# A down product fed with three bf16 parts, and two up tiles moved in front of it

## The chip, the cores and the metric

The kernel runs on one core of a Trainium2 chip. The metric is the device time of one execution in microseconds. Before the change it is 1221.09 us (median of 3 runs, 1220.27 to 1224.02).

## What is computed

The input x is 4 batches of 512 rows by 256 columns, all float32. A layer norm gives xn. Two branches read xn:

```python
s = attention(xn)          # gated delta rule over 16 heads, 4 key/value heads, with a causal conv and an output norm
x1 = xn @ quantize(w1).T   # 256 -> 704; quantize: clip(round(w / mean|w|), -1, 1)
x2 = xn @ quantize(w2).T
hidden = sigmoid(x1) * x2
g = silu(hidden @ quantize(w3).T)   # 704 -> 256
out = x + s * g
```

The weights of the feed-forward branch are ternary after quantizing: -1, 0 or 1.

## The kernel before, in words

The program has a small opening block (layer norm, transposes), a long block for the attention branch, and a last block for most of the feed-forward branch. The engines meet at the end of each block: nothing of the next one starts before all engines are through.

**The attention block** runs 16 groups (4 batches by 4 key/value heads). Each engine has an order of stages written out by hand (`ORDER`, lines 76 to 89), and `bodies` (line 126) unrolls it over the groups; the final body, behind the last group, holds only the stages in `BACK`: scaling of the outputs (`FS`, ScalarE), transposing them (`OT`, TensorE, gated by VectorE), and the output product with its addition (`OUT`). The feed-forward branch starts inside this block. `ternary` (line 974) makes the ternary weights on VectorE. `split` (line 414) makes GpSimd cut xn into three bf16 parts, high, middle and low, one 128-row half of a batch at a time: four of the eight halves in the attention block, the other four at the start of the last block (line 1153). The up tiles of batch 0 are spread among the last stages through `last=`: TensorE runs tiles 0, 1, 2 ahead of `OT0`, 3 ahead of `OT1`, 4 ahead of `OUT0`, 5 ahead of `OUT1` (`first_ups`, line 613); ScalarE and VectorE have `first_tanhs` (line 755) and `first_hiddens` (line 995), whose tiles 4 and 5 come after everything else of the block.

**An up tile** m (0 to 5; 6 x 128 covers the 704 hidden rows) of batch b is `up` (line 339): for each of w1 and w2, 2 x 3 bf16 matmuls of 512 columns, weights as the stationary operand and the parts of xn as the moving one, into banks 3 and 4 (w1, by turns) and 6 and 7 (w2). `up_tanh` (line 351) on ScalarE makes tanh of the first, `hidden` (line 356) on VectorE adds one and multiplies by the second, into `hid[m]`, float32, 128 x 512 columns. Tile m waits for hidden tile m - 2 to have read its bank; tile 0 waits for hidden tile 5 of the batch before (`b * FM + (m or 1)`, the semaphore starting at 1).

**The down product** of batch b is `down` (line 1198): four column blocks c of 128 rows of x, each 6 matmuls (one for each hidden tile) of 256 columns into bank 0 or 1, with `hid[m]` as stationary operand and the float32 ternary weights `w3[m]` as moving one. Block 0 waits for each hidden tile in turn; block c waits for the gating of block c - 2 to have read its bank. `down_tanh` (line 1183, ScalarE) and `gated` (line 1163, VectorE) follow for each block: two products with tanh and with the attention's output `acc`, then the addition of x. SP (line 1142) reloads x for block c, waits for the addition of that block, stores the result, then issues the reload of the next: the reload of block 0 of a batch goes ahead, those of blocks 1 to 3 come behind the addition of the block before.

**The last block** loops over three turns. In each, every engine works in program order on `down(b)`, then on the six up tiles of batch b + 1; the last down product stands behind the loop. VectorE therefore starts on hidden tile 0 of the next batch only after the gating of block 3.

```python
with pe.Fori(0, NB - 1) as b:
    down(b)
    for m in range(FM):
        up(pe, b + 1, m)
down(NB - 1)
```

Of the kernel before, what the change touches and what calls it, by code (L numbers as in the profile page):

```python
# [18 lines left out]
BF16 = mybir.dt.bfloat16  # L19
I32 = mybir.dt.int32  # L20
ALU = mybir.AluOpType
# [146 lines left out]
def attention_kernel(nc, x, wa, cw, bgk, wo, onw, w1t, w2t, w3t, cst, rows, diag, tri_d, out):  # L168
    ctx = ExitStack()
    with ctx:  # L170
# [159 lines left out]
        w12 = [SG[0][:, j * KD * FP // 2:(j + 1) * KD * FP // 2].bitcast(BF16).rearrange("p (k f) -> p k f", k=KD) for j in range(2)]  # L330
        parts = [t[:, :].bitcast(BF16).rearrange("p (k t) -> p k t", k=KD) for t in (QT[0], BP[0], PT[0])]
        sums, thr, nthr = sqr[0][:, 0:6], sqr[0][:, 16:19], sqr[0][:, 32:35]
        hid = [t[:, j * SEQ:(j + 1) * SEQ] for t in (QT[1], PT[1]) for j in range(3)]
        f_w, f_sum, f_q, f_lo = (sem(x) for x in ("ffn_w_loaded", "abs_sums", "ternary_steps", "split_low"))
        f_up, f_th, f_hid, f_dn = (sem(x) for x in ("up_ready", "up_tanh", "hidden_ready", "down_ready"))

# [17 lines left out]
            act.activation(th[m % 2][:, :], banks[3 + m % 2][:, :], ACT.Tanh, scale=0.5).then_inc(f_th, 1)  # L354

        def hidden(dve, b, m):
            dve.wait_ge(f_th, b * FM + m + 1)  # L357
            dve.wait_ge(f_dn, b * NC + 1)  # L358
            dve.scalar_tensor_tensor(hid[m], th[m % 2][:, :], 1.0, banks[6 + m % 2][:, :],  # L359
                                     ALU.add, ALU.mult).then_inc(f_hid, 1)  # L360


        C = {name: Count(sem(name), per) for name, per in dict(
# [68 lines left out]
        with nc.Block() as block:  # L432
# [197 lines left out]
            def _(act):  # L630
# [124 lines left out]
                def first_tanhs(*ms):  # L755
                    if ms[0] == 0:
                        wait(act, C["gate"], NI - 1, HG)
                    for m in ms:
                        up_tanh(act, 0, m)

                bodies(act, "act", dict(
                    P=conv_start, H=silu_tanh, G=gate_tanh, TK=k_rows, TV=v_rows, E=decay,
# [1 line left out]
                       before=dict(P0=softplus, H0=decays),  # L764
                       last=dict(FS0=lambda: first_tanhs(0, 1), FS2=lambda: first_tanhs(2), FS3=lambda: first_tanhs(3)))
                first_tanhs(4, 5)

            @block.vector
            def _(dve):
# [202 lines left out]
                def ternary(j):  # L972
                    def go():
                        if j < 2:
                            todo = [(w12[j][:, :, 0:F], raw[j].rearrange("p (k f) -> p k f", k=KD),
                                     taps4[:, 0:KD * F].rearrange("p (k f) -> p k f", k=KD), P)]
                        else:
                            todo = [(t[0:r, 0:w], t[0:r, 0:w], taps4[0:r, i * SEQ:i * SEQ + w], r) for i, (t, r, w) in enumerate(
                                ((KT[0], P, SEQ), (Kn[0], P, SEQ), (Vn[0], P, D)))]
                            todo.append((w3[5][0:FR], w3[5][0:FR], taps4[0:FR, 3 * SEQ:3 * SEQ + D], FR))  # L980
                            dve.memset(w3[5][FR:P], 0.0).then_inc(f_q, 1)
                        done = 2 + 2 * j + (j == 2)
                        dve.wait_ge(f_q, done)
                        for i, (dst, src, low, r) in enumerate(todo):
                            dve.tensor_scalar(low, src, nthr[0:r, j:j + 1], None, ALU.is_lt).then_inc(f_q, 1)
                            dve.wait_ge(f_q, done + 1 + 2 * i)
                            dve.scalar_tensor_tensor(dst, src, thr[0:r, j:j + 1], low, ALU.is_gt, ALU.subtract).then_inc(f_q, 1)
                    return go
# [6 lines left out]
                def first_hiddens(*ms):  # L995
                    if ms[0] == 0:
                        ternary(2)()
                    for m in ms:
                        hidden(dve, 0, m)

                dve.sem_inc(f_hid, 1)
                bodies(dve, "dve", dict(
# [2 lines left out]
                       before=dict(Ca0=log_sigmoids, Cc0=decays, Ca1=row_splits), after=ffn,  # L1005
                       last=dict(OT0=lambda: first_hiddens(0, 1), OT1=lambda: first_hiddens(2), OUT0=lambda: first_hiddens(3)))
                first_hiddens(4, 5)

            @block.gpsimd
            def _(pool):  # L1010
# [126 lines left out]
        with nc.Block() as block:  # L1137
# [21 lines left out]
            def _(dve):  # L1159
# [13 lines left out]
                        dve.tensor_tensor(fin[c % 2], ug[c % 2], xin[c % 2], ALU.add).then_inc(f_fin, 1)  # L1173

                with dve.Fori(0, NB - 1) as b:
                    gated(b)
                    for m in range(FM):
                        hidden(dve, b + 1, m)
                gated(NB - 1)

            @block.scalar
            def _(act):
                def down_tanh(b):
                    for c in range(NC):
                        t = b * NC + c
                        act.wait_ge(f_dn, t + 2)
                        act.wait_ge(f_ug, 2 * t - 1 if c > 0 else 2 * t + 1)
                        act.activation(tg[c % 2], banks[c % 2][:, 0:D], ACT.Tanh, scale=0.25).then_inc(f_tg, 1)  # L1188

                with act.Fori(0, NB - 1) as b:  # L1190
                    down_tanh(b)
                    for m in range(FM):
                        up_tanh(act, b + 1, m)
                down_tanh(NB - 1)

            @block.tensor
            def _(pe):
                def down(b):
                    for c in range(NC):
                        t = b * NC + c  # L1200
                        pe.wait_ge(f_ug, 2 * t + 1 if c == 0 else 2 * t - 1)
                        for m in range(FM):
                            if c == 0:
                                pe.wait_ge(f_hid, b * FM + m + 2)
                            mm = pe.matmul(banks[c % 2][:, 0:D], hid[m][:, c * P:(c + 1) * P], w3[m],  # L1205
                                           start=(m == 0), stop=(m == FM - 1))
                        mm.then_inc(f_dn, 1)

                with pe.Fori(0, NB - 1) as b:
                    down(b)  # L1210
                    for m in range(FM):
                        up(pe, b + 1, m)
                down(NB - 1)

# [54 lines left out]
```

## Time and profile before

| what | value |
|---|---|
| median of 3 runs | 1221.09 us (1220.27 to 1224.02) |
| profiled execution, its own time | 1215.87 us |
| its span, first to last instruction | 1214.1 us |
| TensorE matmul busy | 93% of the span |
| VectorE busy | 67% |
| GpSimd busy | 54% |
| ScalarE busy | 50% |
| mean granted TensorE clock | 0.983 |
| last block | about 1118.6 to the end, 95 us |

The time of an execution includes what lies around the span. Busy time of TensorE is a sum over overlapping matmuls: a matmul's record holds its way through the array as well, so the distance between the starts of neighbours, and not the mean length of one, is what one costs in a stream. The granted clock is a share of full speed: 1.00 is 2.4 GHz, 0.5 is 1.2 GHz. In the text, SP is the engine that issues the DMAs of x. In the timeline, the brackets hold the idle time of the engine before the row and what ended it.

### The profile page before, as it was taken

What the parts mean: (1) busy time and instruction counts of PE and PEld (TensorE: products, weight loads), DVE (VectorE), ACT (ScalarE), POOL (GpSimd) and SP (SyncE); (2) the same over time, 40 slices, a digit from 0 to 9 for tenths busy, and PEclk for the clock granted to TensorE, in tenths of its full rate; (3) what the DMA queues carried; (4) which work ended last, traced back from release to release, by engine and by line L of the source; (5) the groups of instructions that cost most, each with busy time, mean ns of one, the idle gap of its engine ahead of it and who ended that gap; (6) DMA issues with size and microseconds to landing.
All of it is one profiled execution on the core that took longest, in us unless ns stands there. A gap on an engine that the chain in (4) does not pass through costs nothing. (4 is left out here: it accounts for less than half of the span.)

```text
span 1214.1 us, 21087 instructions
## 1 busy us (share of the span) xinstructions
PE 1124.1 (93%) x7010; PEld 800.6 (66%) x7010; DVE 815.0 (67%) x1622; ACT 610.1 (50%) x1253; POOL 652.5 (54%) x1279
## 2 busy tenths in 40 slices
PE   3765889999999999999999999999999999788998
PEld 2533657676767676767676767777776767675665
DVE  6554667686868685859595959585958686564433
ACT  1434556565656564747473737474747474422111
POOL 5064656465656656565657474838383838442400
PEclk9788999999999999999999999999999999989999
DMA  3121212222122222222222222121312120300111
GB/s 109 53 53 45 53 46 54 63 54 63 54 63 53 63 54 62 54 63 54 63 53 55 62 53 63 48 68 32 71 41 71 40 68 29 96 18 5 44 43 48
DMA packets 99094, 66.23 MB, mean 55 GB/s; under 512 B 76528, under 2 KB 84016, under 8 KB 98992
## 3 DMA queue, kind: packets, MB, share of 16 engines
q1 hardware_dynamic: 87643, 44.01, 13.8%
q10 hardware_dynamic: 11349, 20.93, 6.0%
q8 instruction: 55, 0.90, 0.3%
q14 instruction: 47, 0.39, 0.1%
HBM read 54.03 MB, written 10.88 MB: 53 GB/s over the span
## 5 line engine op out<-in xcount | busy, mean ns | idle before, releaser
L441 PE MATMUL bank<-xnT,wt 128*128 128x512 f32 x640 | 311.8, 611 | 16.9 <-ACT gr L688 12.3
L1030 POOL TENSOR_TENSOR blkt<-blkU,blkB 128x126 f32<-128x126 f32 (+22 forms) x496 | 209.5, 422 | 49.1 <-DMA blkB<-diag 11.5
L777 DVE SCALAR_TENSOR_TENSOR taps<-taps,cwt 128x511 f32<-128x511 f32 (+2 forms) x288 | 223.2, 788 | 8.7 <-ACT taps L637 4.2
L1033 POOL TENSOR_TENSOR blkU<-blkU,blkt 128x126 f32<-128x126 f32 (+22 forms) x496 | 199.8, 403 | 38.9
L441 PEld LDWEIGHTS bank<-xnT,wt 128*128 128x128 f32 x640 | 115.8, 195 | 124.7 <-issue 104.2
L504 PE MATMUL bank<-wot,OT 128*128 128x256 f32 x512 | 121.0, 379 | 0.2 <-DVE acc L912 0.2
L1066 POOL TENSOR_TENSOR Kh<-Kn,wk 128x512 f32<-128x512 f32 x48 | 52.2, 1088 | 109.2 <-PE bank L589 109.2
L504 PEld LDWEIGHTS bank<-wot,OT 128*128 128x128 f32 x512 | 93.7, 190 | 17.8 <-issue 7.6
L710 ACT ACTIVATE RY<-bank,rk 128x512 f32<-128x512 f32 x64 | 43.8, 684 | 118.1 <-PE bank L565 117.6
L1059 POOL TENSOR_TENSOR fo<-fx,nhalf 128x16 f32<-128x16 f32 x16 | 48.0, 2999 | 92.0 <-DVE fx L900 92.0
L659 ACT ACTIVATE th<-bank 128x512 f32<-128x512 f32 x64 | 38.2, 597 | 113.1 <-PE bank L441 113.1
L579 PE MATMUL bank<-RY,PT 128*128 128x128 f32 x512 | 92.1, 277 | 0.0
L736 ACT ACTIVATE OB<-OB,fo 128x128 f32<-128x128 f32 x256 | 81.2, 389 | 16.7 <-POOL fo L1059 16.6
L800 DVE SCALAR_TENSOR_TENSOR SG<-th,bank 128x512 f32<-128x512 f32 x64 | 43.9, 686 | 63.4 <-ACT th L659 61.9
L870 DVE SCALAR_TENSOR_TENSOR RY<-bank,eG,Vn 128x128 f32<-128x128 f32 x192 | 54.1, 345 | 41.4 <-PE bank L554 41.4
L1016 POOL TENSOR_TENSOR QT<-QT,gr 128x512 f32<-128x512 f32 x48 | 61.0, 1270 | 33.9 <-ACT gr L688 33.9
L886 DVE SCALAR_TENSOR_TENSOR S<-S,dec,bank 128x128 f32<-128x128 f32 x128 | 35.9, 344 | 63.3 <-PE bank L589 54.4
L577 PE MATMUL bank<-S,QT 128*128 128x128 f32 x384 | 75.6, 279 | 2.3 <-ACT RY L710 2.3
L649 ACT ACTIVATE th<-taps 128x512 f32<-128x512 f32 x96 | 60.6, 632 | 32.2 <-DVE taps L777 31.8
L579 PEld LDWEIGHTS bank<-RY,PT 128*128 128x128 f32 x512 | 74.9, 194 | 0.0
L636 ACT COPY taps<-bank 128x512 f32<-128x512 f32 x96 | 55.8, 581 | 36.7 <-PE bank L441 33.0
L1041 POOL TENSOR_SCALAR ku<-kx 128x4 f32<-128x4 f32 x16 | 3.7, 232 | 130.7 <-DVE kx L806 130.7
(184 smaller groups left out, 2268.5 us busy)
## 6 DMA issues: line engine op xcount, KB each, us to landing
wt<-in_wa ACTq DMA_DIRECT2D x31, 512.0 KB, 3.6
wot<-in_wo SPq DMA_DIRECT2D x16, 512.0 KB, 3.6
blkB<-diag SPq DMA_DIRECT2D x16, 512.0 KB, 4.0
diag<-BP SPq DMA_DIRECT2D x64, 64.0 KB, 2.0
blkU<-in_cst SPq DMA_DIRECT2D x16, 256.0 KB, 2.7
tri_d<-blkU SPq DMA_DIRECT2D x16, 256.0 KB, 2.0
U<-tri_d SPq DMA_DIRECT2D x128, 32.0 KB, 2.8
wt<-in_wa ACTq DMA_DIRECT2D x15, 256.0 KB, 2.7
```

What stands on the lines that cost most here:

```text
L441: mm = pe.matmul(bank(name)[:, :], wt[:, t if t < 6 else t - 4, kk, :], xnT[:, kk, bass.ds((n // NG) * SEQ, SEQ)], start=(kk == 0), stop=( ...
L504: mm = pe.matmul(bank(f"OUT{c}")[:, 0:D], OT[c % 2][:, h * P:(h + 1) * P], wot[:, h, :], start=(h == 0), stop=(h == HG - 1))
L577: pe.matmul(bO[:, h * P:(h + 1) * P], heads(QT[p], c)[:, h, :], S[:, h * P:(h + 1) * P], start=True, stop=False)
L579: mm = pe.matmul(bO[:, h * P:(h + 1) * P], heads(PT[p], c)[:, h, :], RY[:, h * P:(h + 1) * P], start=(c == 0), stop=True)
L636: act.copy(xr[t % 2][:, :], bank(f"P{t}")[:, :])
L649: act.activation(th[t % 2][:, :], cacc[t % 2][:, :], ACT.Tanh, scale=0.5).then_inc(C["th"].sem, 1)
L736: last = act.activation(o, o, ACT.Identity, scale=fo[:, 4 * c + h:4 * c + h + 1])
L777: dve.scalar_tensor_tensor(a[:, d:SEQ], b[:, 0:SEQ - d], cwt[:, t, 3 - d:4 - d], a[:, d:SEQ], ALU.mult, ALU.add).then_inc(C["conv"].sem, 1)
L870: last = dve.scalar_tensor_tensor(RY[:, h * P:(h + 1) * P], bO[:, h * P:(h + 1) * P], eG[:, n * 16 + j:n * 16 + j + 1], Vn[p][:, c * P:(c ...
L1016: pool.tensor_tensor(q, q, gr[:, :], ALU.mult).then_inc(C["qt"].sem, 1)
L1030: pool.tensor_tensor(t, col, row, ALU.mult).then_inc(sub.sem, 1)
L1033: pool.tensor_tensor(u, u, t, ALU.subtract).then_inc(sub.sem, 1)
```

## The change

Each hidden tile is written as float32 into one of three buffers `hf`, and then cut into three bf16 parts `hp[0..2][m]`: ScalarE copies the high part, VectorE subtracts it (the first rest stays in `hf`), ScalarE copies the middle part, VectorE subtracts that into the low part. On ScalarE that is `upper_parts(m)` (high copy of tile m, middle copy of tile m - 1), on VectorE `lower_parts(m)` (first rest of tile m, low part of tile m - 1). They are called one tile late: `upper_parts(m - 1)` behind `up_tanh(m)`, `lower_parts(m - 1)` behind `hidden(m)`. The down product takes three bf16 matmuls where it took one float32 one, with the ternary weights `w3b` in bf16 (laid into `T32`), and waits for the low part of each tile, `f_r1`. A hidden tile waits for the low part of the tile three before it; a high copy waits for the down product of the batch before, since the parts have one buffer each. In the last block, up tiles 0 and 1 of batch b + 1, with their tanh and hidden operations, stand in front of the down product of batch b on all three engines; the parts of tile 0 are made behind the gating.

The core of the diff:

```diff
-        hid = [t[:, j * SEQ:(j + 1) * SEQ] for t in (QT[1], PT[1]) for j in range(3)]
+        tiles = [t[:, j * SEQ // 2:(j + 1) * SEQ // 2].bitcast(BF16) for t, k in ((QT[1], 8), (PT[1], 8), (BP[1], 2)) for j in range(k)]
+        hp = [tiles[FM * a:FM * (a + 1)] for a in range(3)]
+        hf = [BP[1][:, SEQ * (j + 1):SEQ * (j + 2)] for j in range(3)]
+        w3b = T32[:, 0:FM * D // 2].bitcast(BF16)
...
         def hidden(dve, b, m):
-            dve.wait_ge(f_th, b * FM + m + 1)
-            dve.wait_ge(f_dn, b * NC + 1)
-            dve.scalar_tensor_tensor(hid[m], th[m % 2][:, :], 1.0, banks[6 + m % 2][:, :],
+            t = b * FM + m
+            dve.wait_ge(f_th, t + 1)
+            if not isinstance(t, int) or t > 2:
+                dve.wait_ge(f_r1, t - 2)
+            dve.scalar_tensor_tensor(hf[m % 3], th[m % 2][:, :], 1.0, banks[6 + m % 2][:, :],
                                      ALU.add, ALU.mult).then_inc(f_hid, 1)
+
+        def upper_parts(act, b, m):
+            if m < FM:
+                act.wait_ge(f_hid, b * FM + m + 2)
+                act.wait_ge(f_dn, b * NC + 1)
+                act.copy(hp[0][m], hf[m % 3]).then_inc(f_h0, 1)
+            if m >= 1:
+                act.wait_ge(f_r0, b * FM + m)
+                act.copy(hp[1][m - 1], hf[(m - 1) % 3]).then_inc(f_h1, 1)
+
+        def lower_parts(dve, b, m):
+            if m < FM:
+                dve.wait_ge(f_h0, b * FM + m + 1)
+                dve.tensor_tensor(hf[m % 3], hf[m % 3], hp[0][m], ALU.subtract).then_inc(f_r0, 1)
+            if m >= 1:
+                dve.wait_ge(f_h1, b * FM + m)
+                dve.tensor_tensor(hp[2][m - 1], hf[(m - 1) % 3], hp[1][m - 1], ALU.subtract).then_inc(f_r1, 1)
...
                     for m in ms:
                         up_tanh(act, 0, m)
+                        if m:
+                            upper_parts(act, 0, m - 1)
...
                 first_tanhs(4, 5)
+                upper_parts(act, 0, FM - 1)
+                upper_parts(act, 0, FM)
...
                     for m in ms:
                         hidden(dve, 0, m)
+                        if m:
+                            lower_parts(dve, 0, m - 1)
...
                 first_hiddens(4, 5)
+                lower_parts(dve, 0, FM - 1)
+                lower_parts(dve, 0, FM)
...
                 with dve.Fori(0, NB - 1) as b:
+                    hidden(dve, b + 1, 0)
+                    hidden(dve, b + 1, 1)
                     gated(b)
-                    for m in range(FM):
+                    lower_parts(dve, b + 1, 0)
+                    for m in range(2, FM):
                         hidden(dve, b + 1, m)
+                        lower_parts(dve, b + 1, m - 1)
+                    lower_parts(dve, b + 1, FM - 1)
+                    lower_parts(dve, b + 1, FM)
                 gated(NB - 1)
...
                 with act.Fori(0, NB - 1) as b:
+                    up_tanh(act, b + 1, 0)
+                    up_tanh(act, b + 1, 1)
                     down_tanh(b)
-                    for m in range(FM):
+                    upper_parts(act, b + 1, 0)
+                    for m in range(2, FM):
                         up_tanh(act, b + 1, m)
+                        upper_parts(act, b + 1, m - 1)
+                    upper_parts(act, b + 1, FM - 1)
+                    upper_parts(act, b + 1, FM)
                 down_tanh(NB - 1)
...
                             if c == 0:
-                                pe.wait_ge(f_hid, b * FM + m + 2)
-                            mm = pe.matmul(banks[c % 2][:, 0:D], hid[m][:, c * P:(c + 1) * P], w3[m],
-                                           start=(m == 0), stop=(m == FM - 1))
+                                pe.wait_ge(f_r1, b * FM + m + 1)
+                            for a in range(3):
+                                mm = pe.matmul(banks[c % 2][:, 0:D], hp[a][m][:, c * P:(c + 1) * P], w3b[:, m * D:(m + 1) * D],
+                                               start=(m == 0 and a == 0), stop=(m == FM - 1 and a == 2))
                         mm.then_inc(f_dn, 1)
 
                 with pe.Fori(0, NB - 1) as b:
+                    up(pe, b + 1, 0)
+                    up(pe, b + 1, 1)
                     down(b)
-                    for m in range(FM):
+                    for m in range(2, FM):
                         up(pe, b + 1, m)
                 down(NB - 1)
```

The ternary step for w3 keeps its instructions and writes its result into `w3b` as bf16 where it wrote it back in place.

## Rows read from the trace of the kernel before

**Rows 1.** Head of the page: span, then busy time (share) and instructions of each engine.

```profile
span 1214.1 us, 21087 instructions
PE 1124.1 (93%) x7010; PEld 800.6 (66%) x7010; DVE 815.0 (67%) x1622; ACT 610.1 (50%) x1253; POOL 652.5 (54%) x1279
```

**Rows 2.** Chain that ended last, last block: start us, us, what.

```profile
1146.39 10.36 PE bank L1205 x48
...
1156.75 15.54 PE bank L346 x72
```

**Rows 3.** bf16 matmuls of 256 columns: timeline of TensorE (start us, us, what); group by form.

```profile
614.91 0.83 PE L478 MATMUL bank<-GX,HX 128*128 128x256 bf16 x6
...
L478 PE MATMUL bank<-GX,HX 128*128 128x256 bf16 x128 | 19.4, 274 | 1.4 <-DVE gr L813 0.9 <-ACT taps L637 0.5
```

**Rows 4.** Groups by line and form: busy us, mean ns, idle before; VectorE, then ScalarE.

```profile
L777 DVE SCALAR_TENSOR_TENSOR taps<-taps,cwt 128x510 f32<-128x510 f32 x96 | 82.3, 857 | 2.3
...
L954 DVE TENSOR_TENSOR BP<-BP 128x512 f32<-128x512 f32 x1 | 0.7, 693 | 0.0
...
L956 DVE CAST BP<-BP 128x512 bf16<-128x512 f32 x1 | 0.4, 426 | 0.0
...
L730 ACT ACTIVATE o<-OB 128x512 f32<-128x512 f32 x64 | 40.0, 626 | 3.6 <-DVE so L892 2.2
```

**Rows 5.** End of the first block: timeline of VectorE, then of TensorE.

```profile
1116.74 0.42 DVE L912 TENSOR_TENSOR acc<-bank,acc 128x256 f32<-128x256 f32 x1 [1.30 <-PE bank L504]
1117.09 1.28 DVE L359 SCALAR_TENSOR_TENSOR PT<-th,bank 128x512 f32<-128x512 f32 x2
...
1119.04 1.12 PE L1205 MATMUL bank<-KT,QT 128*128 128x256 f32 x4 [2.33 <-DVEq L1161]
```

**Rows 6.** Last outputs of the first block: timeline of ScalarE, VectorE, TensorE.

```profile
1095.62 2.43 ACT L736 ACTIVATE OB<-OB,fo 128x128 f32<-128x128 f32 x8
...
1096.38 1.27 DVE L359 SCALAR_TENSOR_TENSOR QT<-th,bank 128x512 f32<-128x512 f32 x2
...
1099.71 0.60 PE L496 MATMUL bank<-cs,OB 128*128 128x128 f32 x4
```

**Rows 7.** Gating of batches 0 and 1 (VectorE), the last split (GpSimd), in the timeline.

```profile
1123.63 0.54 DVE L1173 TENSOR_TENSOR gr<-OT,VT 128x256 f32<-128x256 f32 x1 [0.21 <-DVE OT L1169]
...
1134.54 0.66 DVE L1173 TENSOR_TENSOR gr<-OT,VT 128x256 f32<-128x256 f32 x1 [1.31 <-DMA VT<-in_x]
...
1150.71 0.42 DVE L1173 TENSOR_TENSOR gr<-OT,VT 128x256 f32<-128x256 f32 x1 [0.20 <-DVE OT L1169]
...
1159.93 0.42 DVE L1173 TENSOR_TENSOR gr<-OT,VT 128x256 f32<-128x256 f32 x1 [1.64 <-DMA VT<-in_x]
...
1136.28 0.61 POOL L426 CAST PT<-xnT 128x512 bf16<-128x512 f32 x1
```

**Rows 8.** From an up tile to its hidden tile: timeline of TensorE, ScalarE, VectorE.

```profile
1195.44 0.38 PE L346 MATMUL bank<-QT,SG 128*128 x1
...
1195.64 0.60 ACT L354 ACTIVATE th<-bank 128x512 f32<-128x512 f32 x1 [1.99 <-PE bank L346]
...
1196.27 0.69 DVE L359 SCALAR_TENSOR_TENSOR PT<-th,bank 128x512 f32<-128x512 f32 x1 [1.90 <-ACT th L354]
```

**Rows 9.** Timeline of TensorE; stretches: us, busy by engine, granted clock (PEclk), DMA, GB/s.

```profile
52.78 1.11 PE L459 MATMUL bank<-cs,KT 128*128 128x128 f32 x4 [4.76 <-DVE KT L795]
...
52.00:53.00 1.00, 0.22 (x1) 0.22 (x2) 1.00 (x3) 0.00 (x0) 0.00 (x0) 0.62 0.48 155
...
55.00:56.00 1.00, 1.00 (x3) 0.32 (x1) 0.68 (x2) 1.00 (x4) 0.58 (x2) 0.67 0.09 19
...
1080.00:1083.00 3.00, 1.13 (x2) 0.30 (x2) 2.38 (x8) 0.00 (x1) 0.00 (x0) 1.00 0.00 0
1083.00:1086.00 3.00, 2.08 (x8) 1.78 (x8) 2.66 (x3) 0.69 (x1) 0.00 (x0) 0.51 0.00 0
...
1089.00:1090.00 1.00, 1.00 (x6) 0.72 (x6) 0.00 (x0) 0.15 (x1) 0.00 (x0) 0.55 0.00 0
```

More of the change, by code:

```diff
@@ L332, in attention_kernel @@
         sums, thr, nthr = sqr[0][:, 0:6], sqr[0][:, 16:19], sqr[0][:, 32:35]
-        hid = [t[:, j * SEQ:(j + 1) * SEQ] for t in (QT[1], PT[1]) for j in range(3)]
+        tiles = [t[:, j * SEQ // 2:(j + 1) * SEQ // 2].bitcast(BF16) for t, k in ((QT[1], 8), (PT[1], 8), (BP[1], 2)) for j in range(k)]
+        hp = [tiles[FM * a:FM * (a + 1)] for a in range(3)]
+        hf = [BP[1][:, SEQ * (j + 1):SEQ * (j + 2)] for j in range(3)]
+        w3b = T32[:, 0:FM * D // 2].bitcast(BF16)
+        f_h0, f_r0, f_h1, f_r1 = (sem(x) for x in ("hidden_high", "first_rest", "hidden_middle", "hidden_low"))
         f_w, f_sum, f_q, f_lo = (sem(x) for x in ("ffn_w_loaded", "abs_sums", "ternary_steps", "split_low"))
@@ L977, in go @@
                         else:
-                            todo = [(t[0:r, 0:w], t[0:r, 0:w], taps4[0:r, i * SEQ:i * SEQ + w], r) for i, (t, r, w) in enumerate(
+                            todo = [(w3b[0:r, i * SEQ:i * SEQ + w], t[0:r, 0:w], taps4[0:r, i * SEQ:i * SEQ + w], r) for i, (t, r, w) in enumerate(
                                 ((KT[0], P, SEQ), (Kn[0], P, SEQ), (Vn[0], P, D)))]
-                            todo.append((w3[5][0:FR], w3[5][0:FR], taps4[0:FR, 3 * SEQ:3 * SEQ + D], FR))
-                            dve.memset(w3[5][FR:P], 0.0).then_inc(f_q, 1)
+                            todo.append((w3b[0:FR, (FM - 1) * D:FM * D], w3[5][0:FR], taps4[0:FR, 3 * SEQ:3 * SEQ + D], FR))
+                            dve.memset(w3b[FR:P, (FM - 1) * D:FM * D], 0.0).then_inc(f_q, 1)
                         done = 2 + 2 * j + (j == 2)
```

## The prediction

> **What bounds the kernel now.** I read the page's head, the chain that ended last, then the timelines of single engines around the two places that the diff touches. TensorE is busy for 93% of the span [rows 1]: look for what the change does to the work on TensorE, and for where it makes TensorE wait. The chain shows the last stage as one unbroken run of TensorE: a down product of one batch takes 10.36 us for 48 matmul instructions (24 products of two instructions each, 216 ns apart), an up product 15.54 us for 72, also 216 ns apart, so a whole turn takes 25.90 us (1146.39 to 1172.29) and one up tile, 12 of its instructions, 2.59 us [rows 2]. Behind the last down product stands no TensorE but the gating of four column blocks, paced by the reload of x: the additions of one batch start at 1150.71 and 1159.93, 9.22 us for three steps, and the last one waited 1.64 us for the DMA [rows 7]. The profiled execution took 1215.87 us around a span of 1214.1, which is 5.2 us under the median of the runs shown (1221.09). I work out a difference in this execution and lay it on that median.
>
> **The matmuls.** 24 products of two instructions become 24 x 3 bf16 ones of 256 columns. Six such, each with other weights, span 0.83 us with the last one's tail in it: (0.83 - 0.27) / 5 = 0.11 us apiece [rows 3]. I take 0.109, half the 216 ns of 512 columns plus a little: 72 x 0.109 = 7.85 us, a gain of 2.51 us per batch, 10.0 us for four, and one column block falls from 2.59 to 1.96 us. Bounds: 0.098 (the weight load, if it alone set the pace) to 0.128. The Trainium skill (TensorE: Matmul & The Clock Gate, "Back-to-back issue gap") gives 131 ns for 512 columns and 81 ns for 128 in a sustained stream; the trace has 216 ns for 512, so it does not agree. By that rule, midway by columns, a down product would take about 7.0 us, and the sum would be some 3 us lower.
>
> **The parts.** Each hidden tile now needs, behind tanh (ScalarE) and the product (VectorE), two copies on ScalarE and two subtractions on VectorE: high copy, first rest, middle copy, low part. A subtraction is like the 0.693 us of line 954; below it a one-input cast takes 0.426, above it a product of three inputs 0.857. A copy of 128x512 out of SBUF is like line 730's 0.626; I take 0.61, since the same width from a bank takes 0.60 [rows 4, 8]. Per up tile VectorE has 0.69 x 3 = 2.1 us and ScalarE 1.8 us, against 2.59 us of TensorE: neither becomes the bound in mid-stream. What counts is each place where TensorE runs out of other work. There are four.
>
> **1. The end of the first block.** VectorE comes to the last two hidden tiles only after the last output addition, at 1117.09, and is through at 1118.37. TensorE, idle since 1116.7, starts the next block at 1119.04 [rows 5]. Now VectorE does nine operations there: two hidden tiles and seven subtractions, because tile 3's are queued behind hidden tile 4. At 0.64 us from start to start, the first rest of tile 5 begins six operations on (1120.93) and ends at 1121.62; ScalarE copies until 1122.28, VectorE subtracts until 1123.02. The block ends **4.7 us later** (1123.02 against 1118.37). All engines meet there, so nothing hides it.
>
> TensorE's idle time grows from 2.3 to 7.0 us, and its clock will not survive that. Rows: after 4.76 us of idleness the granted clock was 0.5 (1.2 GHz) from about 52.4 to 55.3; after three us with 1.13 us of work in them it was there from 1083.1 to 1089.9 [rows 9]. So 3.0 to 6.8 us at half speed, of which continuous work loses half, less where TensorE was idle: 1.3 to 3.4 us. I take **2.0**, nearer to the first, which had one long gap and dense work behind it. The Trainium skill (the same page, Part 1) says that the throttled state is the default and activity lifts it; the rows agree.
>
> Ahead of that, in the last outputs of the first block, I cost the new copies and subtractions at nothing. ScalarE must now wait for hidden tile 0 (1097.05) and copy before it scales the first output blocks. It would scale block 0 until 1098.9 and block 1 until 1100.2, while TensorE wants the first at 1099.71 [rows 6]. The cover is 0.8 us of TensorE's own up tiles; were it gone, the loss would be what the scaling is late. The bf16 ternary weights cost what the f32 ones did: same instructions, same columns.
>
> **2. The first turn of the last block.** The up tiles 0 and 1 go ahead of the down product on all three engines. The order before: TensorE from 1119.04 to 1146.39 (27.35 us), with 1.4 us lost to hidden tile 0 behind the gating. New, from TensorE's start S: clock 2.0, two up tiles 5.18, column block 1.96, then 2.54 us to the end of the first addition (1124.17 - 1121.63 before) gives S + 11.7. The other three additions took 11.03 us there, with GpSimd splitting until 1136.89, and 9.22 us without [rows 7]; about two thirds of them now fall into GpSimd's time, so 10.2: S + 21.9. Behind them VectorE has the first rest of tile 0, then hidden tile 2, on which TensorE's up tile 4 waits: S + 23.2. Two more tiles end at S + 28.4, **1.05 us more** than before, the clock's 2.0 included.
>
> **3. The next two turns.** At the start of a turn TensorE's up tile 0 now follows up tile 5 at once and wants its bank back from hidden tile 5. From the end of a tile's issue slot (1195.44) tanh starts at 1195.64 and the hidden tile is done at 1196.96, so 1.56 us of waiting with the release [rows 8]; before, the down product lay in that gap. Counted from the down product's start: first addition done at 1.96 + 2.15 = 4.11, the last at 13.33, hidden tile 2 at 14.58, TensorE on at 14.62, where up tiles 2 and 3 were through at 7.85 + 5.18 = 13.03: another 1.6 us, from the x reloads, which a faster down product doesn't shorten. A turn is 14.62 + 5.18 + 1.56 + 5.18 = 26.54 us against 25.90: **0.64 us more, twice**. SP's queue itself is unchanged, two DMAs per column block.
>
> **4. The last down product.** It has no up tiles ahead. The low part of tile 5 is done 4.84 us after the tile's slot (hidden tile 5 starts at 0.83, the first rest of tile 5 three operations later at 2.75 and ends at 3.44; copy until 4.10, subtraction until 4.84), plus three matmuls: column block 0 is through after 5.2 us, before after 2.59: **2.6 us more**. After it the gating by x reloads, 3.07 us a step, is as before; matmuls at 1.96 us a block are no bound.
>
> **Sum.** 4.7 + 1.05 + 2 x 0.64 + 2.6 = 9.6 us, 0.8% slower: 1230.7 us.
>
> **Rivals.**
> A second drop of the clock (0.18): in the last 5 us before the final down product TensorE has few matmuls, as in 1080 to 1083, where the clock fell soon after [rows 9]. If column blocks 1 to 3 run at half speed, they take 3 x 3.92 us instead of fitting under the x reloads, and the end comes 11.8 + 2.1 = 13.9 us after block 0 instead of 11.4: 2.5 us, and with 3.4 us at the seam in place of 2.0 the sum is 13.5: 1234.6. It decides where the idle gaps before the last product are long enough. The Trainium skill, the same page, says that idle time between bursts of matmuls sends the clock back.
> Cheap parts (0.10): subtractions at 0.43 us. That takes 1.5 us from the seam, 1.1 from the last tile and 0.3 from each turn, 3.5 in all; with the x reloads undisturbed (1.0 less) and 1.3 us for the clock (0.7 less) the sum is 4.4: 1225.5. The row of line 954 speaks against it, the same operation on the same types.
> Everything covered (0.04, the other side): only TensorE's own work decides. It needs each tile's parts done before TensorE runs out of other matmuls, that is within 5.2 us, the two up tiles in front; 4.84 is under that. Then the four products gain 10.0 us, the last tile gives back 2.6: 1213.7. For it: the parts of mid-stream do fit. Against it: at the seam no up tile can run before the engines have met, and the bank of up tile 0 and the x reloads wait on VectorE, not on parts.
> That the product isn't shortened by splitting (0.02): 0.128 us a matmul cost 9.2 us a product, and the sum grows by about 1.1.
>
> **Chances and range.** The forecast has 0.66. 0.3%, 3.7 us, is about what a measurement can tell from no change. Faster by more takes the fourth case: 0.04. Within it takes cheap parts, most of that case once the clock or the matmuls are mild too: 0.08. Slower takes the rest: 0.88. For the range: subtractions between the bounds are worth -3.5 to +3, the clock -0.7 to +1.4, matmuls -0.6 to +1.1, the reloads about 1 each way; taken together not all at their ends, 1225.0 to 1237.0, which takes in the second clock drop and about half of cheap parts.
>
> **What would show it.** Right: down matmuls 0.109 us apart; the last vector operation of the first block near 1123 and TensorE at 0.5 clock behind it; a gap of 1.5 us before up tile 0 and one like it before up tile 4 in each turn; the last product's column block 0 about 5.2 us after the last up tile. Wrong: no gap at tile 4 (then x reloads overlap better), a low part that takes under 0.5 us, or a lasting lower clock.

## The result, and the profile after

The changed kernel takes 1231.70 us (median of 6 runs, 1229.99 to 1234.41), the kernel before 1220.94 in the same comparison (1220.27 to 1224.02). The ratio is 1.0084, 95% interval 1.0069 to 1.0099: 0.8% slower, 8 to 12 us. One execution of the kernel before (1599 us, granted clock 0.70) and one of a variant further below (1510 us, 0.73) are left out of all ratios, since no other execution of this study was near them.

The head of the page after (span, then busy time and instructions of each engine):

```profile
span 1228.2 us, 21359 instructions
PE 1119.4 (91%) x7066; PEld 797.3 (65%) x7106; DVE 844.2 (69%) x1670; ACT 635.8 (52%) x1301; POOL 654.3 (53%) x1279
```

TensorE's busy time is smaller than before [rows 1], its share of the span too: the product got cheaper and the time grew, so waits were added. The profiled execution of the changed kernel is 14.1 us longer in its span than the one of the kernel before, more than the medians show. Where the excess lies is read first. One instruction of GpSimd, which waits for the first keys, stands at 55.34 before and here in the timeline of after:

```profile
59.02 0.23 POOL L1073 TENSOR_SCALAR ku<-kx 128x4 f32<-128x4 f32 x1 [41.80 <-DVE kx L834]
```

3.7 us of the 14.1 are there before anything of the change has run. The stretch from 42 to 60 us shows what they are, first in the kernel before (us, busy time of PE, PEld, DVE, ACT, POOL with their counts, granted clock, DMA share, GB/s), then in the changed one:

```profile
42.00:60.00 18.00, 11.00 (x43) 6.05 (x42) 13.79 (x34) 10.93 (x21) 2.60 (x7) 0.91 0.13 38
```

```profile
42.00:60.00 18.00, 11.98 (x27) 5.46 (x25) 12.41 (x28) 10.46 (x18) 0.90 (x2) 0.69 0.13 38
```

The granted clock is 0.91 in one and 0.69 in the other, for the same instructions. The runs below show both kinds of opening in kernels with and without the parts (mean clock from 30 to 60 us 0.77 in the kernel before and in the one with the parts only, 0.62 in the changed one and in the one with the order only), so this is a difference between executions and not an effect of the change. I therefore use a second measure beside the medians: the distance from the start of the last output addition of the first block (1116.74 before, 1120.78 after) to the start of the last addition of x (1211.49 and 1225.66). It is 94.75 us before and 104.88 after: **10.1 us** for all that the change does, where the forecast had 9.6. It leaves out whatever differs ahead of the last output addition.

**The end of the first block**, VectorE's timeline of after (start us, us, what; it answers to [rows 5]):

```profile
1120.78 0.42 DVE L940 TENSOR_TENSOR acc<-bank,acc 128x256 f32<-128x256 f32 x1 [1.30 <-PE bank L528]
1121.12 0.68 DVE L365 SCALAR_TENSOR_TENSOR BP<-th,bank 128x512 f32<-128x512 f32 x1
1121.72 0.68 DVE L380 TENSOR_TENSOR BP<-BP,QT 128x512 f32<-128x512 f32 x1
...
1124.92 0.68 DVE L380 TENSOR_TENSOR BP<-BP,QT 128x512 f32<-128x512 f32 x1
1125.52 1.46 DVE L383 TENSOR_TENSOR BP<-BP,PT 128x512 bf16<-128x512 f32 x2
```

Two hidden tiles and seven subtractions follow the last addition, and end at 1126.98: 5.86 us from the first hidden tile's start, against 1.28 before. Note that a row with x2 merges two subtractions, of which the second began only when its copy was there. TensorE's timeline, then busy times and granted clock of two stretches (columns as above):

```profile
1128.17 0.63 PE L350 MATMUL bank<-BP,SG 128*128 x1 [7.42 <-POOL QT L450]
```

```profile
1118.00:1126.00 8.00, 2.74 (x13) 2.08 (x11) 5.53 (x10) 2.80 (x5) 0.00 (x0) 0.93 0.00 1
1126.00:1132.00 6.00, 3.83 (x10) 1.65 (x12) 0.90 (x2) 0.26 (x1) 4.43 (x6) 0.53 0.07 22
```

The bracket says 7.42 us idle; one record is missing ahead of this row (23 matmuls of a tile instead of 24), so TensorE starts 0.43 us earlier, at 1127.74. The granted clock is 0.53 of full speed from 1126 to 1132: TensorE comes out of 7.0 us of idleness (1120.74 to 1127.74) and runs about ten of the first up tile's twelve matmuls at 1.2 GHz, 0.43 us apart in place of 0.22.

**A turn**, the chain that ended last of after (start us, us, what):

```profile
1150.75 5.37 PE bank L350 x24
1156.14 0.61 ACT th L358
1156.77 0.70 DVE BP L365
...
1157.82 5.13 PE bank L350 x23
1162.95 1.98 PE bank L1250 x18
...
1176.16 0.69 DVE BP L380
1176.84 0.61 DVE BP L365
1177.50 5.37 PE bank L350 x24
```

Before, the chain was TensorE from end to end [rows 2]. Now it leaves TensorE twice in a turn: at 1156.14 for tanh and hidden tile 5 (up tile 0 wants their bank), and after column block 0 at 1164.93 for the gating with its reloads, which ends in a subtraction and hidden tile 2 (1176.84) ahead of up tile 4 at 1177.50. Up tile 4 starts at 1150.75, 1177.50 and 1204.21: turns of 26.75 and 26.71 us, 25.90 before.

**The last tile**, the same chain:

```profile
1204.21 5.37 PE bank L350 x24
1209.60 0.61 ACT th L358
...
1213.40 0.70 DVE BP L383
1214.15 0.83 PE bank L1250 x3
1215.01 0.39 ACT Kh L1226
```

From the last up tile's slot end (1204.21 + 5.18 = 1209.39) to the tanh of column block 0 it is 5.62 us; before, 2.79 (1198.03 to 1200.82). TensorE's clock had fallen once more by then: with the columns as above, the granted clock, third from the end, is 0.50.

```profile
1214.00:1217.00 3.00, 2.88 (x15) 2.04 (x15) 1.37 (x4) 0.38 (x1) 0.00 (x0) 0.50 0.02 5
```

### The profile page after: what moved, and what is told of

Read it like the earlier page. It is cut to its first block and busy times, and to the rows that moved or that the text cites. A ratio compares the mean times of both kernels' runs of the same rounds, so it can differ in the third digit from the quotient of the medians.

```text
span 1228.2 us, 21359 instructions
## 1 busy us (share of the span) xinstructions
PE 1119.4 (91%) x7066; PEld 797.3 (65%) x7106; DVE 844.2 (69%) x1670; ACT 635.8 (52%) x1301; POOL 654.3 (53%) x1279
## 5 line engine op out<-in xcount | busy, mean ns | idle before, releaser
L1062 POOL TENSOR_TENSOR blkt<-blkU,blkB 128x126 f32<-128x126 f32 (+22 forms) x496 | 206.4, 416 | 48.9 <-DMA blkB<-diag 11.2
L1065 POOL TENSOR_TENSOR blkU<-blkU,blkt 128x126 f32<-128x126 f32 (+22 forms) x496 | 204.8, 413 | 38.9
```

The lines of the kernel that those rows point to most:

```text
L1062: pool.tensor_tensor(t, col, row, ALU.mult).then_inc(sub.sem, 1)
L1065: pool.tensor_tensor(u, u, t, ALU.subtract).then_inc(sub.sem, 1)
```

## Experiments

All are compared with the kernel before on the same chip; "beside the changed kernel" is the difference of the ratios times 1220.5 us, and the distance is the one defined above.

| kernel | ratio to before (95% interval) | beside before | distance, us |
|---|---|---|---|
| changed kernel | 1.0084 (1.0069, 1.0099) | +10.3 | 104.9 |
| parts only | 1.0102 (1.0078, 1.0126) | +12.4 | 108.9 |
| order only | 1.0023 (1.0005, 1.0040) | +2.8 | 96.8 |
| bank of tile 4 | 1.0053 (1.0037, 1.0069) | +6.5 | 102.0 |
| parts in the gaps | 1.0019 (1.0001, 1.0037) | +2.3 | 99.4 |
| four reload buffers | 0.9996 (0.9982, 1.0010) | -0.5 | 94.6 |
| all three | 0.9919 (0.9897, 0.9942) | -9.9 | 85.4 |
| before, four reload buffers | 0.9976 (0.9959, 0.9992) | -2.9 | 92.0 |
| high part only | 1.0076 (1.0053, 1.0100) | +9.3 | 105.7 |
| filled seam | 1.0097 (1.0080, 1.0115) | +11.8 | 103.6 |
| all three, two blocks at once | 0.9934 (0.9915, 0.9954) | -8.1 | 85.0 |
| before, four buffers and gaps | 0.9971 (0.9955, 0.9988) | -3.5 | 90.8 |

The theory is the prediction's: the change pays by VectorE's chain and the clock at the end of the first block, by the gating and the bank wait in the turns, and by the last tile. The rival that it has to be told from is that the moved tiles, or TensorE's work, are what counts.

### Parts only

```diff
 with pe.Fori(0, NB - 1) as b:
-    up(pe, b + 1, 0)
-    up(pe, b + 1, 1)
     down(b)
-    for m in range(2, FM):
+    for m in range(FM):
         up(pe, b + 1, m)
```

and the same order on ScalarE and VectorE, where the parts of tile 0 then follow hidden tile 1.

> The three parts and the bf16 product stay; in the last block the order is that of the kernel before (down product, then all six up tiles). Theory (the parts cost by their chain at the seam and by holding VectorE, wherever they stand): the seam keeps its 4.7 us and the slow clock; every turn from the second on has column block 0 only 5.2 us after the last up tile, the last addition 16.6 us after it and up tile 2 at 17.2 us, so 27.6 us a turn against 26.7 in the changed kernel and 25.9 before; the first turn is about 1 us shorter than in the changed kernel. Sum: 0.8 us above the changed kernel, 11 to 12 us above the kernel before. Rival (the moved tiles are what costs): 3 us or more below the changed kernel.

Measured: 12.4 us above before, 2.2 above the changed kernel (expected 0.8; the intervals of the two overlap). Its chain has two whole up stages in a row, 27.80 us apart (expected 27.6):

```profile
1165.87 15.57 PE bank L350 x72
...
1193.67 15.70 PE bank L350 x72
```

So the parts cost as much without the moved tiles, and the rival falls: moving the tiles is not what costs. By the distance the order with the moved tiles is even 4.0 us the better one (104.9 against 108.9), where 0.8 was expected. The clock has a share in that. In the first turn four up tiles of this kernel (48 matmuls at 1141.18) took 12.05 us, 10.53 in a kernel below, with a granted clock of 0.66 from 1140 to 1145.

The chain does not show the path that was expected for the turn, over the reloads, because two paths tie. Hidden tile 0, behind the last addition and its reload, ends at 1198.76, and up tile 2 starts at 1198.82, only 0.13 us after TensorE was free for it. TensorE was as late as that because 60 matmuls of the down product took 8.43 us instead of 6.5: the granted clock was 0.65 from 1184 to 1188.

### Order only

```diff
-hid = [t[:, j * SEQ:(j + 1) * SEQ] for t in (QT[1], PT[1]) for j in range(3)]
+hids = [t[:, j * SEQ:(j + 1) * SEQ] for t in (QT[1], PT[1], BP[1]) for j in range(4)]
+def hid(b, m):
+    return hids[m + 6 * (b % 2)] if m < 2 else hids[m]
...
-with pe.Fori(0, NB - 1) as b:
+for b in range(NB - 1):
+    up(pe, b + 1, 0)
+    up(pe, b + 1, 1)
     down(b)
-    for m in range(FM):
+    for m in range(2, FM):
         up(pe, b + 1, m)
```

> The float32 product and the float32 hidden tiles of the kernel before, with up tiles 0 and 1 in front of the down product; the turns are unrolled and tiles 0 and 1 have a second buffer, nothing else differs. Theory: no seam cost, no wait for VectorE before up tile 4, but up tile 0 waits 1.6 us for hidden tile 5 in the second and third turn, and the first turn is 0.3 us shorter: 2.9 us above the kernel before (27.5 us a turn). Rival (a bank wait is hidden, the order is free or a gain): the kernel before or up to 1.5 us under it.

Measured: 2.8 us above before (expected 2.9; 2.1 by the distance), and the chain has the turn at 27.57 us (1150.71 to 1178.28), as expected:

```profile
1150.71 5.34 PE bank L350 x24
1156.05 10.36 PE bank L1219 x48
1166.41 10.37 PE bank L350 x48
...
1178.28 5.34 PE bank L350 x24
```

The float32 down product is 10.36 us here, with no wait behind it. The gap is all between 1166.41 + 10.37 = 1176.78 and 1178.28: the bank wait alone.

### The bank wait

```diff
-pe.wait_ge(f_hid, b * FM + (m or 1))
+pe.wait_ge(f_hid, (m or 1) if isinstance(b, int) else b * FM + m)
```

and the same for `up_tanh`. Up tile 0 uses banks 3 and 6, last read for hidden tile 4, so the wait for tile 5 protects nothing. Before, the down product stood in that gap, and the extra count cost nothing.

> The changed kernel, with up tile 0 and its tanh waiting only for hidden tile 4 of the batch before, whose bank and buffer they take. Theory: the 1.6 us gap in front of up tile 0 goes in two turns and nothing takes its place, since the low part of tile 5 is done 4.8 us after its slot and the two up tiles last 5.2: 3.2 us under the changed kernel, turns of 25.1 us. Rival (the parts or the gating take the gap back): within 1 us of the changed kernel.

Measured: 3.8 us under the changed kernel (expected 3.2; 2.9 by the distance). Up tile 4 starts 25.00 us apart:

```profile
1153.41 10.53 PE bank L350 x48
1163.95 1.98 PE bank L1250 x18
...
1178.41 10.53 PE bank L350 x48
```

Nothing took the gap's place: up tiles 4, 5, 0 and 1 run as one piece of 48 matmuls, 10.53 us, where the chain broke off after 24 before.

### The parts in the gaps

```diff
-last=dict(..., OUT0=lambda: first_hiddens(3))
-first_hiddens(4, 5)
-lower_parts(dve, 0, FM - 1)
+last=dict(..., OUT0=lambda: first_hiddens(3), OUT1=lambda: first_hiddens(4),
+          OUT2=lambda: first_hiddens(5), OUT3=lambda: lower_parts(dve, 0, FM - 1))
 lower_parts(dve, 0, FM)
```

> The changed kernel, with hidden tiles 4 and 5 of the first batch and their parts done in VectorE's gaps ahead of the last three output additions; one subtraction is left behind them. Theory: the first block ends about as early as in the kernel before, TensorE idles about 2.5 us instead of 7 and keeps its clock: 4.7 + 2.0 = 6.7 us under the changed kernel. Rival (the clock falls all the same, or the additions get late and the output product with them): 4.7 us or less.

Measured: 7.9 us under the changed kernel (expected 6.7, within the intervals). One subtraction is left on VectorE behind the last addition, where the changed kernel has nine operations, and TensorE idles 1.99 us:

```profile
1120.86 0.42 DVE L940 TENSOR_TENSOR acc<-bank,acc 128x256 f32<-128x256 f32 x1
1121.19 0.68 DVE L383 TENSOR_TENSOR BP<-BP,PT 128x512 bf16<-128x512 f32 x1
...
1122.67 0.39 PE L350 MATMUL bank<-QT,SG 128*128 x1 [1.99 <-PEq L456]
```

The granted clock stays at 1.00 over the seam. The additions did not get late: from GpSimd's instruction in the opening to the last one it is 1061.8 us here and in the changed kernel. The edit removed both terms, the chain and the clock, and doesn't tell them apart.

By the distance the gain is only 5.5 us (99.4 against 104.9). At the seam itself it is 7.1: the first down product begins 7.0 us after the last addition, 14.1 in the changed kernel. But this execution lost its clock further on, in the first turn, behind a wait of 2.72 us for hidden tile 2. The chain has

```profile
1144.13 7.05 PE bank L350 x24
```

for two up tiles that take 5.37 us at full clock: 1.7 us of the seam's gain are gone there.

### Chain or clock: the filled seam

```diff
+for j in range(28):
+    pe.matmul(banks[5][:, :], w12[0][:, 0, 0:P], parts[0][:, 0, 0:SEQ], start=True, stop=True)
```

behind TensorE's last stage of the first block.

> The changed kernel with 28 extra bf16 matmuls of 512 columns on TensorE behind the last output product of the first block, into a bank that nobody reads (6.1 us of work in the 7 us for which it stands idle). They compute nothing of the result. Theory (the seam costs 4.7 us by VectorE's chain and 2.0 by the slow clock, two separate terms): the granted clock stays at 1.0 and the kernel is 2.0 us under the changed one, no more, since the chain stays. Rival (no clock cost, the first up tile waits for something else anyway): no change; or the whole 6.7 us, if the seam was TensorE's start and not the chain.

Measured: the whole time does not show it. 11.8 us above before is not less than the changed kernel's 10.3, and the intervals overlap. TensorE's timeline does:

```profile
1122.81 5.99 PE L653 MATMUL bank<-QT,SG 128*128 128x512 bf16 x27
1129.79 0.39 PE L350 MATMUL bank<-QT,SG 128*128 x1 [0.99 <-PEq L456]
```

27 recorded matmuls fill the wait and the clock is 1.00 behind it. The first down product begins 12.2 us after the last addition of the first block (1129.79 + 5.18 = 1134.97 against 1122.80), in the changed kernel 14.1 (1134.87 against 1120.78): 1.9 us, the price of the clock. VectorE's chain is as long as it was (1123.14 to 1129.00). Of the 1.9 us the distance keeps 1.3. In its profile 3.0 us are lost where the edit touches nothing: from GpSimd's instruction in the opening to the last addition it is 1064.8 us (58.04 to 1122.80), 1061.4 before and 1061.8 after. Most of it lies in two places. Counted from GpSimd's instruction, VectorE's are 0.4 us behind those of the changed kernel at 165 us, 1.8 at 181, 1.5 at 1087 and 3.0 at 1095. At both places the granted clock differs, here first, then in the changed kernel:

```profile
165.00:170.00 5.00, 3.30 (x5) 1.54 (x6) 1.06 (x2) 1.68 (x3) 3.42 (x4) 0.73 0.63 183
1090.00:1096.00 6.00, 4.75 (x24) 4.49 (x26) 2.96 (x4) 0.69 (x1) 0.00 (x0) 0.72 0.00 0
```

```profile
165.00:170.00 5.00, 2.60 (x6) 1.25 (x7) 1.67 (x4) 1.68 (x3) 3.34 (x5) 1.00 0.54 164
1090.00:1096.00 6.00, 5.17 (x34) 3.83 (x36) 3.18 (x3) 1.90 (x3) 0.00 (x0) 1.00 0.00 0
```

The profile of the kernel with the bank wait removed loses 2.1 us in the same way, near 1090 alone (0.56 from 1090 to 1096). So in the profiled execution the missing 2 us are covered by clock drops elsewhere. That the same happened in the executions behind the median is likely, not shown.

### Four reload buffers

```diff
-xin = (VT[:, 0:D], VT[:, D:2 * D])
+xin = (VT[:, 0:D], VT[:, D:2 * D], X32[:, 0:D], X32[:, D:2 * D])
...
+for c in range(NC):
+    sp.dma_start(xin[c], x[c * P:(c + 1) * P, :]).then_inc(f_xin[c], 16)
 with sp.Fori(0, NB - 1) as b:
     for c in range(NC):
         t = b * NC + c
-        sp.wait_ge(f_fin, t + 1 if c == 0 else t)
-        sp.dma_start(xin[c % 2], x[bass.ds(t * P, P), :]).then_inc(f_xin, 16)
         sp.wait_ge(f_fin, t + 2)
         sp.dma_start(out[bass.ds(t * P, P), :], fin[c % 2]).then_inc(f_st[c % 2], 16)
+        sp.dma_start(xin[c], x[bass.ds((t + NC) * P, P), :]).then_inc(f_xin[c], 16)
```

> The changed kernel, with four buffers for the reloaded x: each block's reload is issued a whole batch ahead, behind the store of the same block. Theory: the wait in front of up tile 4 (1.6 us in the second and third turn, 2.8 us in the first) goes, and behind the last product the gating follows TensorE instead of the reloads, 3.3 us less: 9.4 us under the changed kernel, 1 us above the kernel before; turns of 25.1 us. Rival (VectorE's order, not the reloads, holds hidden tile 2): 3 us under the changed kernel or less, all of it from the end.

Measured: 10.7 us under the changed kernel (expected 9.4; 10.3 by the distance), level with the kernel before. The chain stays on TensorE from one bank wait to the next:

```profile
1154.96 5.13 PE bank L350 x23
1160.09 7.86 PE bank L1259 x72
1168.00 10.32 PE bank L350 x47
...
1180.03 5.13 PE bank L350 x23
```

The down product is 7.86 us for 72 matmuls, up tiles 2 to 5 follow it without a gap, and a turn is 25.07 us. The reloads, not VectorE's order, held hidden tile 2.

### The same buffers for the kernel before

The diff is the one above.

> The kernel before with the same four reload buffers, for a fair comparison. Theory: its turns stay at 25.9 us, only the first one loses its 1.4 us wait behind the gating and the end shortens by 1.3 us: 2.7 us under the kernel before. Rival (the reloads cost it as much as they cost the changed kernel): 6 us or more under it.

Measured: 2.9 us under before, 25.90 us a turn (down products at 1147.55 and 1173.45). The same reloads cost this kernel almost nothing: its down product was long enough to hide them.

### All three

The three diffs above (bank wait, gaps, reload buffers) together.

> The changed kernel with four reload buffers, with up tile 0 waiting for hidden tile 4 only, and with the parts of tiles 4 and 5 of the first batch in VectorE's gaps. Theory: TensorE runs without a gap in the turns, 7.85 + 15.54 = 23.4 us each, and the three gains add up (9.4 + 3.8 + 7.9 measured or expected): some 21 us under the changed kernel, 10 to 11 us under the kernel before, about 0.991 of it. Rival (with the waits gone VectorE or ScalarE becomes the bound, 16 us of VectorE's work in a turn being strung out by its order): turns of 24.5 us or more and 6 us under the kernel before or less.

Measured: 20 us under the changed kernel, 9.9 under the kernel before, and turns of 23.40 us without a gap, as expected:

```profile
1150.89 7.86 PE bank L1258 x72
1158.80 10.31 PE bank L350 x47
1169.16 5.13 PE bank L350 x23
1174.29 7.86 PE bank L1258 x72
```

This is the down product's gain (7.86 for 10.36) paid out in full. It beats both kernels. For a fair comparison the kernel before got the repairs that are open to it, the reload buffers and:

```diff
-last=dict(..., OUT0=lambda: first_hiddens(3))
-first_hiddens(4, 5)
+last=dict(..., OUT0=lambda: first_hiddens(3), OUT1=lambda: first_hiddens(4), OUT2=lambda: first_hiddens(5))
```

> The kernel before with four reload buffers and with hidden tiles 4 and 5 of the first batch in VectorE's gaps ahead of the last additions: the repairs that are open to it too. Theory: the first block ends 1.3 us earlier than with the reload buffers alone, so 4 us under the kernel before; the kernel with three repairs stays 6 us under this one. Rival (the seam is set by something other than VectorE): as with the reload buffers alone, 2.9 us under the kernel before.

Measured: 3.5 us under before, only 0.6 under the version with the buffers alone by the ratios and 1.2 by the distance (91.99 and 90.79). The ratios do not decide between 4 us and the rival's 2.9; the distance is for the theory, which had 1.3. The kernel with three repairs is 6.3 us under it (5.4 by the distance), about 0.5%; that is what three bf16 parts, with the moved tiles, are worth here once they are covered.

### High part only

```diff
-for a in range(3):
+for a in range(1):
     mm = pe.matmul(banks[c % 2][:, 0:D], hp[a][m][:, c * P:(c + 1) * P], w3b[:, m * D:(m + 1) * D],
-                   start=(m == 0 and a == 0), stop=(m == FM - 1 and a == 2))
+                   start=(m == 0 and a == 0), stop=(m == FM - 1 and a == 0))
```

> The changed kernel with a down product of the high parts alone: 24 matmuls instead of 72 for a batch, the products of the middle and low parts are left out; both parts are still made and waited for. A down product takes 2.6 us instead of 7.85. Theory (the turn is set by column block 0, the reloads and the bank wait, not by TensorE): only the earlier end of column block 0 counts, 1.3 us in each turn, 25.3 us a turn, and 0.5 us at the end: 4.5 us under the changed kernel. Rival (TensorE's work sets the turn): 5.2 us for each product ahead of up tiles, 16 us or more under it.

Measured: 1.0 us under the changed kernel (4.5 expected, 16 by the rival), with intervals that overlap, and 0.8 us over it by the distance. Two thirds of the down product's matmuls are gone, and nothing is gained. The rival falls. The theory's size was wrong too, and the chain shows why:

```profile
1148.59 8.12 PE bank L350 x24
...
1176.78 5.37 PE bank L350 x24
...
1202.44 6.81 PE bank L350 x24
```

A run of two up tiles (24 matmuls) should take 5.37 us, as at 1176.78. It takes 8.12 and 6.81 at the other two: the granted clock was 0.5 from about 1147 to 1154, again from 1168 to 1171 and from 1202 to 1205. The run of 8.12 starts behind 3.88 us of idleness. Without its 2.75 us that turn (1148.59 to 1176.78) would be 25.4 us, and the next one is 25.66; 25.3 was expected. So the theory had the turn right. What it left out is that TensorE, waiting longer for the gating, lost its clock three times and gave the saved time back. That the longer waits are the reason is read from where the drops lie; no run isolates it.

### Two column blocks at once

```diff
+for m in range(FM):
+    pe.wait_ge(f_r1, b * FM + m + 1)
+    part(0, m)
+    part(1, m)
+for c in (2, 3):
+    pe.wait_ge(f_ug, 2 * (b * NC + c) - 1)
+    for m in range(FM):
+        part(c, m)
```

in the last down product only, on top of the three repairs; `part(c, m)` is the three matmuls of a tile.

> The kernel with all three repairs, and in the last down product column blocks 0 and 1 share the wait for the parts: five tiles of both, then tile 5 of one and of the other. Theory (the last product costs 2.6 us because TensorE has only a fifth of it to do during the wait): block 1 is through 0.33 us behind block 0 instead of 1.96: 1.6 us under the kernel with three repairs. Rival (behind the last product the gating on VectorE, 1.3 us a block, sets the end): 0.5 us or less.

Measured: no gain (0.9934 against 0.9919, intervals overlapping; the distance is 0.4 us shorter, where the theory had 1.6 and the rival 0.5 or less). The rival's size was right, by a mechanism I had not priced. TensorE's timeline:

```profile
1201.22 0.39 PE L1265 MATMUL bank<-T,QT 128*128 128x256 bf16 x2 [1.06 <-DVE OT L1209]
```

Block 2 wants block 0's bank back and waits 1.06 us for its gating. The time won ahead of block 1 was lost there.

## Why the prediction was right

The forecast of 1230.7 us stands against 1231.7, and 9.6 us of change against 10.1 by the distance and 10.8 by the medians. The four places of the forecast make up the whole distance, so the sum is not right by luck. TensorE's start behind the last addition is 4.66 us later (6.96 against 2.30), the first turn 1.00 longer, the next two 1.66 together, the tanh of the last product's first block 2.83 later: 10.15, forecast 4.7, 1.05, 1.28 and 2.6. Step by step:

**The matmuls**: 0.109 us apiece; 72 take 7.86 us (7.85 forecast). The figures of the Trainium skill for a sustained stream ("TensorE: Matmul & The Clock Gate", "Back-to-back issue gap") would have given 7.0, an estimate midway between them by columns; the measurement decides against them.

**The end of the first block**: 4.7 us forecast for the chain, 5.86 - 1.28 = 4.6 found. The clock: 2.0 forecast, 1.9 in the filled seam. Taking both away gave 7.9 of an expected 6.7, 5.5 by the distance, and 7.1 at the seam itself. One reading of the forecast was a little off: by rows 9 the clock was at 0.5 from 52.2 to 55.7 rather than from 52.4 to 55.3, so the lower bound is 3.4 us at half speed and not 3.0. The 2.0 that was taken does not hang on it. The copies and subtractions ahead of it cost nothing, as said: from tanh of tile 0 to the last addition it is 24.15 us before (1092.59 to 1116.74) and 24.12 after (1096.66 to 1120.78). The rule of the Trainium skill ("TensorE: Matmul & The Clock Gate", Part 1) that the clock is throttled unless activity lifts it agrees with 0.53 behind the seam and with the turns of the high-part kernel.

**The first turn**: up tile 4 was forecast 23.2 us after TensorE's start, and came at 23.0 (1127.7 to 1150.75).

**The next two turns**: 26.54 us forecast, 26.7 found (0.83 us more than before in place of 0.64, the term that was furthest off in proportion), with the two waits where they were said to be; each went when its cause was taken away (3.8 us for the bank wait, where 3.2 were expected; 10.7 for the reloads with the end, where 9.4 were).

**The last product**: 2.6 us forecast, 2.8 found. What the sum did not hold is that the second drop of the clock happened: the granted clock was 0.50 from 1214 to 1217. It had been given a chance of 0.18 as the first rival, with a price of 2.5 us. So the first rival was right about the event and wrong about its price. The last additions of x start at 1216.34, 1219.41, 1222.53 and 1225.66, 3.1 us apart as before: the reloads hid the slow matmuls, all but 0.3 us in block 0 (its last three matmuls took 0.83 us, 0.52 in the kernel with the parts only). In a kernel whose end isn't paced by reloads it would count.

**The other rivals**: cheap parts fall, a subtraction took 0.69 us. Everything covered was not what this diff does, but the kernel with three repairs reaches it, and even below (1211.2, against 1213.7 for that case), since the reload buffers also shorten the end.

Two of the later expectations missed, both on the generous side: the high-part kernel (the clock) and the two blocks at once (the bank). Three more fit by one measure and not by the other, each time with a clock drop in the trace that the expectation had not counted: the parts alone (4.0 us over the changed kernel by the distance, 0.8 expected), the parts in the gaps (5.5 us of 6.7), and the filled seam, borne out by its trace and not by its whole time.

## What to carry to other kernels

A cheaper product brings nothing while the work that it used to cover is paced by something else: ask what hid behind the old 10.36 us. Here it was four reloads issued one behind the other, a wait one count too strict, and the tail of a block. When a stage gets a longer chain of small steps on other engines, look first at the seams, where engines meet or the stage has no successor to hide it, and spread the chain into the gaps ahead. And price TensorE's idle time twice, once as time and once as clock: a repair at one place can lose part of its gain to a drop at another.

## What the runs showed of the hardware

The granted clock is not the same in every execution of the same instructions. From 30 to 60 us its mean was between 0.62 and 0.77 over the 13 profiles of this study, with the same instructions in all of them and 3.8 us between the extreme positions of the same GpSimd instruction (55.21 to 59.02). Drops came elsewhere too, in some profiles and not in others: from 165 to 170 us 0.73 in the filled seam and 1.00 in the changed kernel, from 1090 to 1096 0.72 and 1.00, beside 1.4 and 1.5 us lost. So profiled executions were compared here only from a common instruction on.

Idle time that the engine could have afforded, by the chain, was not free: with the down product cut to a third, two up tiles took 8.12 us in place of 5.37, and some 3.5 us of expected gain were lost. A wait of 2.72 us in the first turn of the kernel with the parts in the gaps was followed by 7.05 us for the same work; the waits of 1.47 us before an up tile in the changed kernel (at 1204.21) were not.
